# Gating of 8 experts: squared residuals from Gram blocks, expert weights loaded in the attention

**Profiler page.** One profiled execution on the slowest core, in us unless ns is written; L12 is line 12 of the kernel. 1 busy time (PEld: TensorE's weight loads), 2 busy tenths in 40 slices (PEclk: granted clock), 3 DMA queues, 4 the chain that ended last, 5 costly groups with the idle time before them and its releaser, 6 DMA issues. The chain is left out here.

```text
span 668.0 us, 13103 instructions
## 1 busy us (share of the span) xinstructions
PE 608.1 (91%) x4275; PEld 485.3 (73%) x4276; DVE 381.9 (57%) x1037; ACT 302.6 (45%) x801; POOL 147.2 (22%) x163
## 2 busy tenths in 40 slices
PE   3898999998999896999999989989999987998997
PEld 1566666766746796999999976668888875535675
DVE  3366888877552121222222226659888975497676
ACT  0675666663331020222221214479999973464100
POOL 2262223311026470000000007510000210092000
PEclk9898999999699897999999999989999997899899
DMA  7162222122793269678876318747888900300000
GB/s 221 46 195 55 72 59 60 52 60 99 238 311 124 68 212 278 197 208 263 253 226 222 123 40 251 236 161 144 156 170 151 186 3 1 144 1 1 14 22 21
DMA packets 61868, 89.25 MB, mean 134 GB/s; under 512 B 18372, under 2 KB 53773, under 8 KB 61562
## 3 DMA queue, kind: packets, MB, share of 16 engines
q1 hardware_dynamic: 49822, 56.21, 31.1%
q10 hardware_dynamic: 7756, 20.57, 9.9%
q0 software_dynamic: 4240, 11.84, 6.1%
HBM read 65.78 MB, written 19.74 MB: 128 GB/s over the span
## 5 line engine op out<-in xcount | busy, mean ns | idle before, releaser
L1091 PE MATMUL bank<-xgT,w 128*128 128x200 f32 x576 | 105.8, 342 | 8.0 <-issue 8.0
L1091 PEld LDWEIGHTS bank<-xgT,w 128*128 128x128 f32 x576 | 101.3, 197 | 8.7 <-issue 8.7
L1028 ACT ACTIVATE gel_e<-bank,b 128x200 f32<-128x200 f32 x72 | 26.8, 423 | 125.5 <-PE bank L1091 125.5
L1333 ACT ACTIVATE ys<-xn,least 112x375 f32<-112x375 f32 x128 | 76.6, 601 | 1.3 <-DVE least L1415 0.9
L1415 DVE CUSTOM_DVE_ANT_0 xn<-bank,bias 112x375 f32<-112x375 f32 x128 | 65.8, 546 | 12.5 <-PE bank L1542 12.3
L541 DVE TENSOR_TENSOR attn<-attn,keep 125x448 f32<-125x448 f32 x96 | 63.7, 725 | 11.3 <-ACT attn L511 11.0
L1549 PE MATMUL bank<-const,ys 112*125 112x112 f32 x384 | 62.6, 273 | 0.0
L1549 PEld LDWEIGHTS bank<-const,ys 112*125 112x125 f32 x384 | 60.8, 192 | 1.3 <-issue 0.3
L511 ACT ACTIVATE attn<-bank 125x448 f32<-125x448 f32 x96 | 45.4, 545 | 31.0 <-PE bank L639 30.8
L1542 PE MATMUL bank<-ks,qd 128*112 128x376 f32 x128 | 54.5, 429 | 1.8 <-DVE qs L1388 1.3
L445 POOL TENSOR_TENSOR qd<-q,const 128x448 fp32r<-128x448 f32 x32 | 35.5, 1138 | 90.2 <-PE bank L639 64.5
(11 more groups left out here) (259 smaller groups left out, 1059.9 us busy)
## 6 DMA issues: line engine op xcount, KB each, us to landing
w<-in_L_ffn_We ACTq DMA_DIRECT2D x10, 1536.0 KB, 9.7
w<-in_L_ffn_We SPq DMA_DIRECT2D x12, 768.0 KB, 7.7
ks<-keys SPq DMA_DIRECT2D x24, 375.0 KB, 6.5
ctxT<-in_ctxT SPq DMA_DIRECT2D x16, 375.0 KB, 3.9
keys<-halves SPq DMA_DIRECT2D x8, 750.0 KB, 5.8
xg<-zeros SPq DMA_DIRECT2D x11, 400.0 KB
qd<-queries SPq DMA_DIRECT2D x60, 56.0 KB, 6.9
w<-in_L_ffn_We SPq DMA_DIRECT2D x2, 1536.0 KB, 9.5
```

The costliest lines, as they stand in the source:

```text
L1091: mm = pe.matmul(m.bank[2 * c + a][:, i * SLOT:(i + 1) * SLOT], m.w1[:, u, k, part * 128:(part + 1) * 128], m.xgT[:, k, :], start=k == 0, ...
L1333: act.activation(p[:, n % PR, :], sm[:, n % PR, :], ACT.Exp, bias=least[:, n % PR:n % PR + 1], scale=-1.0, accum_out=rsum[:, u, h:h + 1]). ...
```

**Old kernel.**

- time, median of 3 runs: 665.39 us (662.36 to 669.5)
- the profiled execution: 669.68 us, span 668.0 us
- PE busy: 608.1 us (91%)
- DVE busy: 381.9 us (57%)
- ACT busy: 302.6 us (45%)
- POOL busy: 147.2 us (22%)

**Computes.**

```
xe = einsum('ti,eir->ter', x, Vg)            # 8 experts, 64 components each
proj = einsum('ter,eir->tei', xe, Vg)
residuals = norm(x[:, None, :] - proj, axis=-1)
rw = softmax(-residuals, axis=1)
mask = rw > 1/8                              # top 1 if no entry at all passes
mask = mask & (the two largest of rw)
w = rw * mask / sum(rw * mask)
...
out = x @ Wp.T + bp + einsum('te,teo->to', w, einsum('ti,eoi->teo', x, We) + be)
```

**Modification.** With `G = Vg^T Vg` of each expert, the squared residual is `|x|^2 + xe^T (G - 2 I) xe`. TensorE makes the Gram products of the pairs in the attention, VectorE turns them into `G - 2 I` on the diagonal blocks. One float32 product by this block for every pair and half of the rows gives `u`; VectorE multiplies it by `xe`, in place; a product by a matrix of ones over each 64 partitions sums it, for four pairs in four groups of 32 columns, and four transposes bring the sums to rows. ScalarE sums the squares of the rows. The weights of six of the eight experts are loaded during the attention, into memory that is no longer read there; ScalarE makes the high halves of all eight, and GpSimd only subtracts. The transposed `Vg`, its loads and the zeroing of their place are gone.

```diff
@@ -90,6 +91,8 @@
     c[:, C_THR:C_THR + THR] = (np.arange(THR) + 1) * SLOT
     c[:, C_LOW:C_LOW + E0 * E0] = np.tril(np.ones((E0, E0)), -1).reshape(-1)
     c[:, C_EPS] = EPS
+    for a in range(2):
+        c[64 * a:64 * a + 64, C_PAIR + a] = 1
     return c
 
...
@@ -1168,8 +1173,11 @@
         second = [flat[0][:, KD * E1 * R1:KD * E1 * R1 + 4 * S], m.xe_last[:]] + [
             ap[:].rearrange("p k n -> p (k n)")[:, 0:4 * S] for ap in (m.wk1, m.wv1)]
         m.xe = [first, second]
-        m.vd = [f[:, i * 2 * D:(i + 1) * 2 * D].rearrange("p (a n) -> p a n", a=2) for f in flat[2:] for i in range(2)]
-        vg_in, vd_zero, vd_in, xe_done, xe_copied = (sem(n) for n in ("vg_in", "vd_zero", "vd_in", "xe_done", "xe_copied"))
+        turned_rows = m.xT[:].rearrange("p k n -> p (k n)")
+        m.gram = turned_rows[:, 0:4 * 128].rearrange("p (q n) -> p q n", q=EP)
+        m.we = [f.rearrange("p (k n) -> p k n", k=KD) for f in (flat[2], flat[3], turned_rows[:, 4 * 128:4 * 128 + 4 * D])]
+        vg_in, gram_zero, g_done, gram_made, xe_done, xe_copied = (sem(n) for n in
+            ("vg_in", "gram_zero", "vv_done", "gram_made", "xe_done", "xe_copied"))
         vg_high, vg_split, turned2_low = sem("vg_high"), sem("vg_split"), sem("turned2_low")
         stat2, mv2, dev2, rstd2, rows2, turned2, turned2_copied = (sem("g" + n) for n in
             ("row_stat", "row_mv", "row_dev", "row_rstd", "rows_done", "turned", "turned_copied"))
@@ -1242,11 +1250,9 @@
                 sp.wait_ge(m.kv_done, 4 * B)
                 sp.dma_start(m.vg, d["VgT"].rearrange("(k p) n -> p k n", p=128)).then_inc(vg_in, 16)
-                sp.wait_ge(vd_zero, EP)
-                for e in range(E1):
-                    a = e % 2
-                    sp.dma_start(m.vd[e // 2][64 * a:64 * a + 64, a, :], d["VgR"][e * R1:(e + 1) * R1, :]).then_inc(vd_in, 16)
-                sp.wait_ge(vd_in, 16 * E1)
+                for q in range(EP - 1):
+                    sp.dma_start(m.we[q], d["WeT"].rearrange("(k p) n -> p k n", p=128)[:, :, 2 * q * D:2 * (q + 1) * D]).then_inc(m.early_in, 16)
+                sp.wait_ge(m.early_in, 16 * (EP - 1))
             @block.gpsimd
             def _(pool):
...
@@ -1273,8 +1279,7 @@
                 pool.wait_ge(qd_zero, 1)
                 read_queries(pool, 0, (2, 3), m.qd_first)
                 pool.wait_ge(ql_copied, 2 * KD)
-                for q in range(EP):
-                    pool.memset(m.vd[q], 0.0).then_inc(vd_zero, 1)
+                pool.memset(m.gram, 0.0).then_inc(gram_zero, 1)
                 for b in range(2, B):
                     turn_mask(b)
                 pool.wait_ge(vg_in, 16)
...
@@ -1488,14 +1493,25 @@
                         cols = slice(t * S, (t + 1) * S)
                         dve.tensor_tensor(m.xTl[:, :, cols], m.bank[t % 2][:, 0:KD * S].rearrange("p (k n) -> p k n", k=KD),
                                           m.xTh[:, :, cols].bitcast(F32), ALU.subtract).then_inc(turned2_low, 1)
+                def make_gram():
+                    dve.wait_ge(gram_zero, 1)
+                    dve.wait_ge(g_done, 2)
+                    for a in range(2):
+                        rows = slice(64 * a, 64 * a + 64)
+                        dve.scalar_tensor_tensor(out=m.gram[rows, :, rows], in0=spread_over(m.ident[rows, rows], 1, EP), scalar=-2.0,
+                                                 in1=m.bank[4][rows, :].rearrange("p (q n) -> p q n", q=EP)[:, :, rows],
+                                                 op0=ALU.mult, op1=ALU.add).then_inc(gram_made, 1)
                 half_stats(0)
                 divide(B - 1, 1)
                 half_rows(0)
                 residual(B - 1, 1)
                 low_rows(0)
                 half_stats(1)
+                make_gram()
                 half_rows(1)
                 low_rows(1)
+                for n in range(2):
+                    weigh_gram(dve, m, n)
             @block.tensor
             def _(pe):
...
@@ -1611,6 +1627,16 @@
                 values(B - 1, 1, 3)
                 turn_sums(B - 1, 1)
                 spread_sums(B - 1, 1)
+
+                def products(first):
+
+                    for q in range(first, first + 2):
+                        for k in range(KD):
+                            mm = pe.matmul(m.bank[4][:, q * 128:(q + 1) * 128], m.vg[:, k, q * 128:(q + 1) * 128],
+                                           m.vg[:, k, q * 128:(q + 1) * 128], start=k == 0, stop=k == KD - 1)
+                    mm.then_inc(g_done, 1)
+                pe.wait_ge(vg_in, 16)
+                products(0)
                 for half in range(2):
                     project_out(B - 1, 1, half)
@@ -1621,6 +1647,15 @@
                         for k in range(KD):
                             mm = pe.transpose(m.bank[t % 2][:, k * S:(k + 1) * S], m.xn[:, t, k * 128:(k + 1) * 128], m.ident[:S, :S])
                         mm.then_inc(turned2, 1)
+                        if t == 1:
+                            products(2)
+                        if t == HB + 1:
+                            pe.wait_ge(gram_made, 2)
+                            pe.wait_ge(xe_copied, 1)
+                            multiply_gram(pe, m, 0)
+                    if half == 1:
+                        pe.wait_ge(xe_copied, 2)
+                        multiply_gram(pe, m, 1)
                     pe.wait_ge(turned2_low, HB * (half + 1))
                     if half == 0:
                         pe.wait_ge(vg_split, 1)
...
@@ -1637,6 +1672,21 @@
     m.close_phase()
 
+def multiply_gram(pe, m, n):
+
+    half, q = n // EP, n % EP
+    if n >= 4:
+        pe.wait_ge(m.z_done, n - 3)
+    pe.matmul(m.bank[4 + n % 4][:, 0:4 * S], m.gram[:, q, :], m.xe[half][q], start=True, stop=True).then_inc(m.u_done, 1)
+
+
+def weigh_gram(dve, m, n):
+
+    half, q = n // EP, n % EP
+    dve.wait_ge(m.u_done, n + 1)
+    dve.tensor_tensor(m.xe[half][q], m.bank[4 + n % 4][:, 0:4 * S], m.xe[half][q], ALU.mult).then_inc(m.z_done, 1)
+
+
 def gated_phase(nc, d, m):
     sem = m.open_phase(nc)
...
@@ -1699,7 +1740,7 @@
         with nc.Block() as block:
             @block.sync
             def _(sp):
-                sp.dma_start(we[:], d["WeT"].rearrange("(k p) n -> p k n", p=128)).then_inc(we_in, 16)
+                sp.dma_start(we_last[:], d["WeT"].rearrange("(k p) n -> p k n", p=128)[:, :, part(EP - 1)]).then_inc(we_in, 16)
                 sp.dma_start(wp[:], d["WpT"].rearrange("(k p) n -> p k n", p=128)).then_inc(wp_in, 16)
                 sp.wait_ge(bb_zero, 1)
                 for first in (0, EB, 32, 32 + EB):
@@ -1722,10 +1763,10 @@
                 split.count = 0
                 pool.memset(bb[:], 0.0).then_inc(bb_zero, 1)
                 pool.memset(w64[:].bitcast(F32), 0.0).then_inc(w64_zero, 1)
-                pool.wait_ge(we_in, 16)
                 for q in range(EP):
                     for k in range(KD):
-                        split(we[:, k, part(q)], weh[:, k, part(q)], wel[:, k, part(q)])
+                        pool.wait_ge(weh_done, KD * q + k + 1)
+                        pool.tensor_tensor(wel[:, k, part(q)], we[q][:, k, :], weh[:, k, part(q)].bitcast(F32), ALU.subtract).then_inc(low_done, 1)
                 pool.wait_ge(wp_in, 16)
                 for k in range(KD):
                     split(wp[:, k, :], wph[:, k, :], wpl[:, k, :])
...
@@ -1737,17 +1778,28 @@
             @block.scalar
             def _(act):
-                c = 0
-                for n in range(B * EP):
-                    act.wait_ge(diff_done, n + 1)
-                    for a in on_act(n):
-                        above(act, sq_done, c - JR + 1)
-                        act.activation(junk[:, c % JR, :], diff[:, n % DR, a, :], ACT.Square,
-                                       accum_out=r2[:, n // EP, 2 * (n % EP) + a:2 * (n % EP) + a + 1]).then_inc(sq_done, 1)
-                        c += 1
-                act.wait_ge(sq_done, c)
-                act.wait_ge(sqv_done, B * EP // 2)
+                def copy_sums(half):
+                    act.wait_ge(sum_done, half + 1)
+                    act.activation(sums[:, half, :], m.bank[2 + half][:, 0:4 * S], ACT.Copy).then_inc(sum_copied, 1)
+
+                def high_expert(q):
+                    for k in range(KD):
+                        act.activation(weh[:, k, part(q)], we[q][:, k, :], ACT.Copy).then_inc(weh_done, 1)
+
+                def norms(half):
+                    for t in range(4 * half, 4 * half + 4):
+                        act.activation(junk[:, t, :], m.xn[:, t, :], ACT.Square, accum_out=norm2[:, t:t + 1]).then_inc(norm_done, 1)
+                high_expert(0)
+                norms(0)
+                high_expert(1)
+                copy_sums(0)
+                norms(1)
+                copy_sums(1)
+                high_expert(2)
+                act.wait_ge(r2_done, 1)
                 act.activation(res[:], r2[:], ACT.Sqrt).then_inc(res_done, 1)
```

(73 more changed lines are left out.)

**Outcome.** Run time went down by 3.9%.

The kernel after takes 640.25 us (median; 635.85 to 645.08) against 664.83 us before (662.36 to 669.5), so the medians differ by 24.6 us. The ratio of the runs on record is 0.9605, with a 95% interval of 0.9554 to 0.9655 (the two medians alone give 0.963). The forecast was 648.5 us with a range of 643 to 656: the direction was right, the gain that it forecast was too small.

What follows compares the result with a forecast made beforehand. The prediction took the gate's chain of residuals, then VectorE's small operations, to bound the span where the change acts. Its sum was 665.4 - 19.6 + 3 = 648.8 us; it predicted 648.5 us, range 643 to 656.

Steps and rivals of the forecast that it cites:

- the new gate: Gated phase: ScalarE limits, exponentials end near 13 us instead of 33.9, count near 18 instead of 37.6; saves about 19.6 us.
- the Gram blocks and two products in the attention's tail, partly inside waits, about 1.5 us: Attention's tail: the added TensorE products, partly hidden in waits, give back about 1.5 us of the gain.
- The only row on the clock that the forecast rested on: Kernel before: TensorE's granted clock already fell to 0.83 where it was busy 5.01 of 8 us.
- I allow 1.5 us more at the lower clock: Shorter gate: TensorE is less densely busy, so a lower granted clock gives back 1.5 us more.
- the forecast's sum: Whole kernel: 665.4 us less 19.6 saved at the gate plus 3 given back, 648.8 us.

**Why the prediction was right in direction and wrong in size.**

The main cause of the gain is the gate: from the start of the gated phase to the count of entries over the threshold it takes 17.28 us where it took 37.63, which is 20.35 of the some 26 us by which the two traces differ from the attention's tail on. The tail is the last stretch of the attention ahead of that phase, from the last 12 products that turn probabilities. The gate came out close to the forecast; what made the forecast miss is mainly the tail, which was forecast to lose time and gained 3.8 us.

**Right in its length, and in part by luck: the new gate.** The forecast went operation by operation: ScalarE would be the limit and end the last copy of sums near 8.4 us after the phase's start, the root near 10.2, the exponentials near 13, and the count, held by GpSimd's subtractions and its split of the pretrained weights, would come near 18. The trace after has 8.1, 10.4, 13.0 and 17.28, and the count's product does wait for GpSimd. But ScalarE was not the limit in the first 8 us. Lines of its timeline (start us, us, what):

```profile
565.25 0.40 ACT L1791 ACTIVATE junk<-xn 112x256 f32<-112x256 f32 x1
565.56 0.19 ACT L1791 ACTIVATION_READ_ACCUMULATOR junk<-xn 112x1 f32 x1
565.65 0.40 ACT L1791 ACTIVATE junk<-xn 112x256 f32<-112x256 f32 x1
...
571.79 0.54 ACT L1783 ACTIVATE sums<-bank 128x448 f32<-128x448 f32 x1 [1.25 <-PE bank L1903]
```

The forecast charged each square 0.41 + 0.19 us, but the read of one square's sum overlaps the next square: squares start every 0.40 us, which is 1.6 us less for eight. What held the copies of sums was TensorE, with VectorE's multiplications: ScalarE stood waiting for the pair sums for 0.43 and 1.25 us. The two errors nearly cancel.

**Not in the forecast: what each half of the change gives.** With the quadratic form kept, but all weights loaded in the gated phase and split by GpSimd as before, the kernel took 653.54 us and the count came 28.43 us after the phase's start. So 9.2 us of the shorter gate come with the quadratic form alone, and a further 11.15 us only when the weights are also loaded earlier and their high halves made by ScalarE. The old split would have been the next bound: 7.3 us of landing, then one of the ten splits after the other on GpSimd, with TensorE's clock at half meanwhile. The reverse, early weights with the old residuals, was not tried. That it would gain nothing is argued only: before, VectorE and ScalarE worked on the residuals to about 608, when GpSimd's splits had already ended near 605.

**Wrong: "the Gram blocks and two products in the attention's tail, partly inside waits, about 1.5 us".** The change makes the products of `Vg` with itself (the Gram products) in the tail, and the first two products by the block made of them; the forecast gave back 1.5 us for that. The tail got 3.8 us shorter instead, 23.62 us for 27.45. In the kernel before TensorE had much waiting there (5.43 of 8 us busy), and its granted clock then fell to half, 0.50, in two stretches; products that take 0.96 us at full clock took 1.70. The added products sit in those waits, TensorE is busy 6.92 of the same 8 us, and the clock stays at 1.00 throughout. This is shown both ways: the unchanged kernel with just this work added, its results unused, has a tail of 23.62 us; the changed kernel without its eight Gram products has one of 26.63 us. A second trace of the unchanged kernel shows the two falls again, with 28.21 us, and a third trace with the added work, the one with the weights late, has 23.63 us. The Trainium skill's page "TensorE: Matmul & The Clock Gate", Part 1, says that the throttled state is the default and that activity releases it, and lists two states, at 1.2 and 2.4 GHz. The traces here agree on the two levels: windows of two microseconds show 0.50 or 1.00, and a value between only next to a change from one to the other; that the lower one is the default no run here shows.

This is the step that failed: the added work was priced as work, less the wait that it fills, and the tail's clock was not in the sum at all, though the trace before has 0.59 and 0.84 there. The only row on the clock that the forecast rested on was one behind the gate, and it was read as a warning for one side only.

**Wrong: "I allow 1.5 us more at the lower clock".** The forecast took TensorE to be less densely busy in the shorter gate, and so at the lower clock behind it. It was less densely busy in the gate, 8.04 of 10 us from 572 to 582, where before it had 13.47 of 14 us from 590 to 604; but the clock did not fall. It stayed at 1.00, and the first 24 expert products took 5.79 us instead of 7.04, which stand in the chain before as

```profile
621.31 7.04 PE bank L1866 x24
```

From the count to the end 1.8 us were gained, where 1.5 were to be lost. In the kernels with the old residuals these 24 products took 7.04, 7.26 and 8.49 us, in the two with the new path of the weights 5.79 and 5.79, and 7.10 with the weights late. So it goes with the arrangement of the gate, but no run isolated it, and the cause stays open. What the traces show is that in the kernel after TensorE still has pretrained products to run behind the count: between the count and the experts it was busy 5.26 of 7.10 us, against 4.55 of 7.74 before. That alone does not settle it, for with the weights late it was busy 5.25 of 7.09 us there, and the 24 products took 7.10.

With the terms as the two traces have them the sum is 665.4 - 20.35 - 3.83 - 1.82 = 639.4 us, within 1 us of the 640.25 us measured. That is 9.4 us below the 648.8 us of the forecast's sum: the tail is 5.3 of them, the stretch behind the gate 3.3, and the gate 0.75.

What stays open: the unchanged kernel with just the added work in its tail gained 3.8 us there in the trace, but its time, 0.9985 of before with an interval from 0.9918 to 1.0052, does not by itself show a gain. Single runs of the kernel after lie 9 us apart, and in the six traces TensorE's idle time ahead of the first mixture's products, far ahead of the change, goes from 8.2 to 24.2 us.

**What to carry to other kernels.**

Before pricing work that a change adds to a stretch with waits, read the granted clock of that stretch at two-microsecond steps: where it is at half and the added work fills the waits, the products around it may get faster by more than the addition costs, as in this tail. When a long stage is replaced by a short one, write down when everything beside it would be ready; here the shorter residuals were worth 9.2 us alone and 20.35 us with the weights moved and split over two engines.

**What the runs showed of the hardware that was not expected.**

No single wait of TensorE in the tail before was long: the longest was 1.14 us, for VectorE, and the clock fell with TensorE busy 5.43 of 8 us.

VectorE's small operations grow when GpSimd is subtracting at the same time. In the run that loads the experts' weights only in the gated phase and lets GpSimd split them, GpSimd works through the whole chain of small operations. Lines of that timeline (start us, us, what), VectorE's and two of GpSimd's:

```profile
580.71 1.26 POOL L1762 TENSOR_TENSOR wel<-wq,weh 128x512 fp32r<-128x512 f32 x1
581.25 0.80 DVE L1839 TENSOR_TENSOR gap<-res,rmin 112x64 f32<-112x64 f32 x1
...
582.82 0.20 DVE L1842 RECIPROCAL rinv<-rsum 112x8 f32<-112x8 f32 x1
583.06 0.89 DVE L1843 TENSOR_TENSOR rw<-ex,rinv 112x64 f32<-112x64 f32 x1
...
586.47 1.26 POOL L1762 TENSOR_TENSOR wel<-ws,weh 128x512 fp32r<-128x512 f32 x1
586.51 1.25 DVE L1852 CAST topf<-topi 112x16 f32<-112x16 uint32 x1
587.80 1.93 DVE L1854 TENSOR_TENSOR hot<-const,topf 112x64 f32<-112x64 f32 x2
```

Before, with GpSimd done by then:

```profile
608.53 0.22 DVE L1796 TENSOR_TENSOR gap<-res,rmin 112x64 f32<-112x64 f32 x1
```

There `rw` took 0.23 us, each `hot` 0.24 in the chain, and the cast `topf` 0.17. So the operations with two tensor inputs grow, and that cast; `over`, with one tensor input, took 0.49 us instead of 0.20. The reciprocal (0.20 us, 0.20 before) and the reduction `rsum` (0.22 in both) do not. Those that grow beside a subtraction end just behind it: subtractions of GpSimd end at 581.97, 583.87, 587.73 and 589.65, and `gap`, `rw`, `topf` and the second `hot` at 582.05, 583.95, 587.76 and 589.73. The Trainium skill's page "GPSIMD Engine Reference", section 1 (Specifications), says that its SBUF interfaces are shared with VectorE, with contention for VectorE instructions in a 2-port perf mode or with two SBUF inputs. This trace agrees for two inputs; in which mode the cast and `over` ran no run here shows. In the kernel after `gap` took 0.72 us, but it costs the count little, since GpSimd's own chain ends as late as VectorE's: VectorE waited 0.18 us for the count's product.
